# One more bf16 matmul of 512 columns at the head of each maxima item of units 0 and 1

**Trace summary.** One profiled execution on the slowest core, in us unless ns is written; L12 is line 12 of the kernel. 1 busy time (PEld: TensorE's weight loads), 2 busy tenths in 40 slices (PEclk: granted clock), 3 DMA queues, 4 the chain that ended last, 5 costly groups with the idle time before them and its releaser, 6 DMA issues.

```text
span 491.3 us, 8466 instructions; the slowest of 8 cores (484.2 to 491.3 us)
## 1 busy us (share of the span) xinstructions
PE 431.2 (88%) x3074; PEld 187.1 (38%) x3082; DVE 331.4 (67%) x595; ACT 264.4 (54%) x386; POOL 137.2 (28%) x222
## 2 busy tenths in 40 slices
PE   3698867578989899999999969999999999989992
PEld 3454533323444544544444444334343323222121
DVE  2798698978787875663656367678768676766132
ACT  2753234267877675544255335422122787879972
POOL 4356550002243340200220322573333313030011
PEclk9976658879999999999999987999999999999998
DMA  7765638830503000000000351767052100000000
GB/s 201 257 190 148 179 90 242 299 67 3 110 24 66 3 4 0 2 3 0 0 1 0 129 129 38 197 212 159 21 178 87 51 17 1 2 1 1 3 21 21
DMA packets 30512, 38.81 MB, mean 79 GB/s; under 512 B 3516, under 2 KB 24896, under 8 KB 29568
## 3 DMA queue, kind: packets, MB, share of 16 engines
q1 hardware_dynamic: 29416, 37.76, 27.4%
q10 hardware_dynamic: 1056, 0.52, 0.4%
HBM read 27.98 MB, written 10.09 MB: 77 GB/s over the span
## 4 chain that ended last, share of the span: by engine, by line
PE 43%; issue 6%; ACT 5%; DVE 5%; POOL 4%; DMA 3%; SPq 0%; POOLq 0%; DVEq 0%; ACTq 0%
PE PS L621 7%; PE PS L815 5%; PE PS L740 4%; PE PS L595 4%; PE PS L752 4%; PE PS L804 4%; PE PS L805 3%; PE PS L568 3%; ACT probs L935 3%; DVE nmax L1120 2%; PE PS L552 2%; PE PS L707 1%; PE PS L547 1%; PE PS L773 1%; DMA kst<-scratch_parts 1%
## 5 line engine op out<-in xcount | busy, mean ns | idle before, releaser
L1120 DVE TENSOR_REDUCE nmax<-PS 128x2 f32<-128x1024 f32 (+3 forms) x152 | 171.8, 1162 | 32.1 <-PE PS L582 16.0
L935 ACT ACTIVATE probs<-PS 128x1024 f32<-128x1024 f32 (+1 forms) x160 | 143.0, 940 | 56.0 <-DVE PS L1137 38.1
L568 PE MATMUL PS<-kst,qst 48*128 48x512 bf16 (+3 forms) x384 | 64.5, 356 | 17.3 <-ACT probs L935 7.7
L595 PE MATMUL PS<-qst,kst 50*128 50x512 bf16 (+3 forms) x384 | 55.9, 342 | 7.7 <-ACT probs L935 3.5
L621 PE MATMUL PS<-probs,vb 128*9 128x512 f32 (+3 forms) x512 | 55.1, 514 | 2.5 <-ACT probs L935 1.5
L1430 POOL TENSOR_SCALAR_AFFINE_SELECT probs<-probs 128x256 f32<-128x256 f32 x64 | 25.2, 407 | 83.4 <-ACT probs L935 82.8
L1324 POOL TENSOR_TENSOR st<-st,const 128x4 f32<-128x4 f32 x34 | 23.6, 706 | 75.6 <-ACT zb L948 49.1
L1137 DVE TENSOR_TENSOR PS<-PS,biasT 128x512 f32<-128x512 f32 x64 | 36.6, 623 | 12.0 <-PE PS L595 11.9
L568 PEld LDWEIGHTS PS<-kst,qst 48*128 48x128 bf16 x384 | 19.8, 97 | 57.7 <-issue 16.7
L595 PEld LDWEIGHTS PS<-qst,kst 50*128 50x128 bf16 x384 | 15.3, 95 | 59.6 <-issue 20.5
L1447 POOL TENSOR_TENSOR t<-t,biasT 128x512 f32<-128x512 f32 x22 | 27.8, 1269 | 35.5 <-DVE t L1298 25.7
(11 more groups left out here) (255 smaller groups left out, 598.9 us busy)
## 6 DMA issues: line engine op xcount, KB each, us to landing
biasT<-scratch_weights SPq DMA_DIRECT2D x64, 128.0 KB, 3.2
qst<-scratch_parts SPq DMA_DIRECT2D x24, 192.0 KB, 3.5
kst<-scratch_parts SPq DMA_DIRECT2D x24, 192.0 KB, 4.8
biasT<-in_rel_t SPq DMA_DIRECT2D x2, 1024.0 KB, 10.0
scratch_parts<-q SPq DMA_DIRECT2D x5, 384.0 KB, 3.4
scratch_parts<-k SPq DMA_DIRECT2D x5, 384.0 KB, 2.6
scratch_parts<-q SPq DMA_DIRECT2D x5, 256.0 KB, 3.0
scratch_parts<-k SPq DMA_DIRECT2D x5, 256.0 KB, 2.3
```

Of the source, the lines that this page charges most:

```text
L568: mm = nc.tensor.matmul(PS[:, place + i, c - keys:c], stack_of(m.qst, i)[:, s, hl // 2, qt * 128:(qt + 1) * 128], stack_of(m.kst, i)[:, s, ...
L595: mm = nc.tensor.matmul(PS[:, ring + i, c:c + T - q0], stack_of(m.kst, i, ROWS + MAX_PARTS)[:, u % 2, hl // 2, kt * 128:(kt + 1) * 128], s ...
L935: act.activation(probs[:, n % 4, :, 0:w], PS[:, r:r + 2, 0:w], ACT.Exp, scale=1.0 if a == 0 else RSQ8).then_inc(free, 2)
L1120: dve.tensor_reduce(m.nmax[:, s, qt].rearrange("p (n i) -> p i n", i=2) [:, :, heads[0] // 2:heads[-1] // 2 + 1], PS[:, place:place + 2, 0 ...
```

**Old kernel.**

| what | value |
|---|---|
| time, median of 3 (lowest to highest) | 492.45 us (492.09 to 494.06) |
| profiled execution: its own time / span of its slowest core | 493.49 us / 491.3 us |
| spans of the 8 cores | 484.2 to 491.3 us |
| mean granted TensorE clock of the cores | 0.928 to 0.944 |
| busy: PE, DVE, ACT, POOL | 431.2, 331.4, 264.4, 137.2 us |

**Task.**

```python
def _L0_attn_ref(x, Wq, Wk, Wv, Wo, rel, ln_gamma, ln_beta):
    # H = 16 heads of 8, T = 512 tokens
    xn = _layernorm(x, ln_gamma, ln_beta)
    q = proj(Wq) / math.sqrt(DH); k = proj(Wk); v = proj(Wv)
    scores = jnp.einsum('bhid,bhjd->bhij', q, k)
    dist = jnp.clip(i[:, None] - i[None, :], 0, MAX_REL)
    scores = scores + rel[:, dist][None]
    scores = jnp.where(causal[None, None], scores, -jnp.inf)
    attn = jax.nn.softmax(scores, axis=-1)
    y = jnp.einsum('bhij,bhjd->bhid', attn, v)
    ...
x = L0_attn_x                                   # (16, 512, 128)
xn = _layernorm(x)
x = x + _L0_attn_ref(xn, ...) + _L0_ffn_ref(xn, ...)   # attention with bias; latent attention + 4 experts
xn = _layernorm(x)
x = x + _L1_attn_ref(xn, ...) + _L1_ffn_ref(xn, ...)   # third attention; 32 experts of width 64
```

**Patch.** Each maxima item of units 0 and 1, right after it has claimed its pair of banks, writes the first bank of the pair with one matmul of 512 columns in bf16. It uses the whole array (the 128x128 identity against the resident bias table). The scores' own matmuls then start the same bank anew, so the result is overwritten. With 11 items in a unit, 2 units and 2 sequences these are 44 matmuls in the program of each core.

```diff
 WARMING = 10, 3
+WARMED_UNITS = {0: (1, 512), 1: (1, 512)}
...
                 place = claim(item)
+
+                count, width = WARMED_UNITS.get(u, (0, 0))
+                for _ in range(count):
+                    nc.tensor.matmul(PS[:, place, 0:width], identb[:], biasR[:, 0].rearrange("p k c -> p (k c)")[:, 0:width], start=True, stop=True)
                 for n, hl in enumerate(heads):
```

**Predicted.** Between 32 and 118 us the work was taken to alternate between PE at a low clock and VectorE as limits. 492.45 + 3.3 (added matmuls) - 4.5 (returned clock) = 491.2 us, range 486.5 to 497.5 us.

**After the run.** New time over old: 1.0055, so slower.

| what | before | after |
|---|---|---|
| time, median of 20 runs (lowest) | 492.80 us (492.09) | 495.43 us (492.80) |
| ratio of after to before, 95% interval | | 1.0055 (1.0037 to 1.0073) |
| profiled execution: own time / span of the slowest core | 493.49 / 491.3 us | 494.68 / 492.7 us |
| mean granted clock of the cores | 0.928 to 0.944 | 0.952 to 0.968 |
| time at 1.2 GHz, mean of the 8 cores | 63.8 us | 42.9 us |

The account below looks back on a forecast made before the run.

Parts of the forecast that it names:

- 3.3 us of cost: Between 32 and 118 us, about 15 items where PE sets the pace pay for their added matmul at the full clock.
- 4.5 us of returned clock: With the clock partly lifted, about 4.5 us back; VectorE lets through some 3.5 us (55-65 us) and 1.5 us (95-105 us).
- Where VectorE is the limit it falls into PE's gaps and costs little.: Added PE work where VectorE sets the pace, as from 65 to 75 us, costs little; no size given.
- The price of one: A 512-column step holds PE 0.22 us at full clock, 0.40 us at low; 44 make 9.7 or 17.6 us.
- A full-array matmul per item may lift: Maxima matmuls use 48 or 64 of 128 rows at clock 0.50; full-array ones may lift it, saving PE at most 4.6 us (55-65 us).
- where I counted on 1.5 us: From 95 to 105 us a full clock saves PE at most 3.5 us; VectorE lets some 1.5 us through.
- The strongest way to end slower: Clock stays at 0.50; some 20 items pay 0.40 us each, 8 us less the part in gaps: about 498 us.

Follow-up runs that it names:

- the 8 such matmuls of unit 1: The change cut to unit 1's 8 added matmuls whose bank pair ScalarE's exponential last released; against the kernel before: 496.62 us, ratio 1.0047 (1.0013 to 1.0082).
- the other 14: The change cut to unit 1's 14 added matmuls whose bank pair VectorE's earlier reduce last released; against the kernel before: 493.95 us, ratio 1.0005 (0.9969 to 1.0040).

**Why the prediction was wrong.**

It forecast 491.2 us, with 3.3 us of cost and 4.5 us of returned clock. The time was 495.43 us, within the range but on the other side of before, 0.55% slower (1.0037 to 1.0073).

**The main cause is that the added matmuls of unit 1 stand between the release of a bank pair and a reduce for which VectorE is already waiting or has no slack.** With the 22 of unit 1 alone the kernel was 1.8 us slower (ratio 1.0037, 1.0015 to 1.0058), with the 22 of unit 0 alone it was 0.6 us faster, a difference that its interval doesn't separate from none (0.9971 to 1.0006). VectorE runs the same instructions in every kernel, so their starts, in the mean of the 8 cores, tell how late a kernel is. By them the whole change lost 2.9 us between 72.5 and 106.6 us, and 2.2 us of it ahead of just five reduces of unit 1: four whose pair had come from ScalarE's exponential, and one right before such a reduce. With only the 8 such matmuls of unit 1 the kernel was 2.3 us slower (1.0047, 1.0013 to 1.0082) and lost 1.8 of these 2.2 us (another 0.9 us went, on seven cores, with a dip of the clock that before doesn't have there, so the 2.3 us aren't all due to the waits); with only the other 14 it lost 0.6 of them, and its time moved by 0.2 us, no measurable difference. These times alone don't tell the 8 from the 14; the waits ahead of the five reduces do. A second, smaller path: at 102 us VectorE waited for scores that TensorE writes behind the last of those 14, and the whole change lost 0.4 us there, the kernel with the 14 alone 0.6 us.

Step by step:

- "Where VectorE is the limit it falls into PE's gaps and costs little." This is the step that failed. From 65 to 75 us VectorE was busy 9.88 us and PE 5.99 us on the slowest core, and I took PE's idle time for room. But PE's idle time there stands in good part before the first matmul of an item, which waits for its bank pair, and the added matmul writes that very pair, so it can begin only when the wait is over (0.61 us of idle time ended by ScalarE, then the added matmul, then VectorE still 0.46 us without work where it had hardly waited before). In the mean of the 8 cores VectorE fell from 9.31 to 8.55 us of that stretch and PE rose from 6.67 to 7.54 us. The prediction put what falls where VectorE is the limit at next to nothing; unit 1's matmuls, most of which lie there, cost 1.8 us alone, and that turned the sign.
- The price of one, 0.22 us at the full clock and 0.40 us at the low one, was the time of its columns alone. In the trace the next matmul starts 0.32 us after it at the full clock (77.69 to 78.01 us) and 0.54 us at the low one. The weight load of that next matmul, 0.10 us, starts no earlier either. So at least 0.10 us comes on top each time, 4.4 us over the 44, of which part is on the path. The Trainium skill, in the page TensorE: Matmul & The Clock Gate, section "The mechanism", says that a weight load runs beside a matmul only where the two use different groups of rows; a matmul over all rows shares them with every load, and the 0.32 us agree with that. So do the 0.32 us of an added matmul on 32 rows, as the next load takes in these rows too.
- "A full-array matmul per item may lift" the clock. It did, more than forecast: between 40 and 63 us the time at 1.2 GHz fell from 17.5 to 2.6 us a core. That the rows at work do it, and not being busy, is shown by the run in which the same 44 matmuls used 32 of the 128 rows: it took 506.87 us, about 11 us more than the change, and from 50 to 60 us PE was busy 10.00 of 10 us at a granted clock of 0.50. The Trainium skill, in the page TensorE: Matmul & The Clock Gate, section "What's actually happening", lets the gate follow how busy TensorE has been. By that rule this stretch would have had 2.4 GHz; the trace has 1.2 GHz, and the measurement decides.
- "About 4.5 us back" was the size of what the clock brings over the path. Net of unit 0's own 22 matmuls VectorE was 0.9 us ahead at 63 us, hardly more than such a mean scatters (0.7 us), and that was the most. With the 44 on 32 rows, without the lifted clock, it was 6.6 us late there. So the clock was worth about 7.5 us to a kernel that has these matmuls in it, and over before hardly any of it was left. From 95 to 105 us, where I counted on 1.5 us, the clock was hardly lifted (0.62 before, 0.67 after, mean of the 8 cores).
- The strongest way to end slower was given as a clock that stays at 1.2 GHz, with 498 us. The kernel ended slower with the clock lifted. When the clock did stay low, in the run with 32 rows, it was 506.87 us: 20 items at 0.40 us on the path, less what hides, were far too little, since VectorE waited 43.1 us ahead of the reduces instead of 31.3 us, and one added matmul held PE 0.54 us at the low clock.

The profiled execution was 2.1 us late at 132 us and only 1.2 us at the end. The gain lies around 290 us, where a dip of the clock was shorter (8.1 us a core before, 5.1 us after, between 280 and 310 us). The kernels with unit 0 alone, unit 1 alone, the 8 and the 14 gained 1.4 to 2.8 us over before in that stretch too, the one with 32 rows 0.1 us, so it is more likely chance in the one profiled execution of before than an effect of the change; this wasn't tested.

**What to carry to other kernels.**

Idle time of an engine is room for extra work only if that work may be done during the wait: work that needs what the wait is for is added behind it, and an engine that waits downstream without slack pays for it. Before adding matmuls for the sake of the clock, look for each at what released its bank and at whether the consumer is already waiting, there or further on; here one unit's matmuls, with the clock that they lifted, cost nothing that could be measured, and the next unit's cost 1.8 us. Work on 32 of the array's rows bought no clock here and cost TensorE as much time as work on all 128.

**What the runs showed of the hardware.**

- The granted clock depended on how many rows the added matmuls used. With 512 columns on 128 rows TensorE had 2.4 GHz with PE busy 8.68 of 10 us (50 to 60 us); the same on 32 rows, among the same other work, left it at 1.2 GHz with PE busy 10.00 of 10 us. The scores' own matmuls start in pairs on the two halves of the array, within 0.01 us of each other, so pairs on 96 of the 128 rows stood in stretches of before that had 1.2 GHz.
- An added matmul kept PE 0.32 us at the full clock where its 512 columns take 0.22 us, and the weight load behind it (0.10 us) started only when it had let go of PE. On 32 rows it was 0.32 us as well, so using all rows isn't what makes it long. That the weight load is the reason is read from these lengths and starts alone.
- 21 us less at half the clock, over the 8 cores' mean, went with a kernel that was 2.7 us slower: mean granted clock (here 0.94 and then 0.96) is not a measure of a kernel.
